# Last stage of a GNN and mixture-of-experts kernel: expert work of the superblock just routed moved into the routing step

## The chip, the cores and the metric

One core of a Trainium2 chip runs the whole program. The metric is device time in microseconds (us), the median of several executions. TensorE is called PE here, VectorE DVE, ScalarE ACT, GpSimd POOL and SyncE SP. Each engine works through its own instruction stream in order and waits on semaphores where it needs another one's result.

## The reference

12,500 nodes with 256 features in f32 and 212,500 weighted edges, sorted by target, go through one graph layer and one mixture-of-experts layer, both with a residual. The first half of the program (layer norm, the sort of edges into blocks, the first sum over edges, batch norm) is not touched. The last stage computes the second sum over edges and the experts:

```python
out = _spmm_plus_eye(rows, cols, vals, out @ W2)     # second sum over edges; x = x + that
...
logits = tokens.astype(jnp.float32) @ router_w.astype(jnp.float32).T
probs = jax.nn.softmax(logits, axis=-1)
rw, re = jax.lax.top_k(probs, TOP_K)                 # TOP_K = 2 of 8 experts
...
for e in range(E):                                   # every expert for every token
    h = jax.nn.gelu(tokens @ w1[e] + b1[e], approximate=False)
    y = h @ w2[e] + b2[e]
    out = out + combine[:, e:e + 1] * y
```

All eight experts are computed for all tokens, and the combine weight is zero for those not chosen, so the amount of work does not depend on the data.

## The kernel before

**Tiles.** Nodes lie in 100 blocks of 125 rows. The last stage takes them in 27 superblocks (`SBL`, `NL` = 27): 23 of four blocks and, at the end, four of two blocks. I call the first full and the second half superblocks. They are numbered from 0; superblocks 0 to 22 are full and 23 to 26 half.

**The three kinds of work in the last stage.**

- *Chunks.* The edges of a block come in 16 main chunks of 128 gathered rows and one tail chunk. POOL gathers a main chunk by an indirect DMA (L1569), up to `GRL` = 20 chunks ahead. ACT scales the gathered rows by the edge weight (L1633, L1636), DVE builds the one-hot selection (L1605) and, for half of the chunks, the low part (L1616), both `LEAD` = 8 chunks ahead of PE. PE multiplies selection by rows: half of the chunks ("whole" ones) in f32 in L1655, the others in two fp32r terms, L1657 and L1659. DVE takes a finished block out of PSUM (L1904).
- *Routing* of a superblock, the generator `first`. It is a chain that goes to and fro between engines, cut by `yield` into seven parts: PE transposes the superblock's sums (tr, L1704), ACT copies them (L1814), PE multiplies by `W2s` (z, L1712), DVE adds (L1916) and normalizes (L1921 to L1934, with a square root on ACT, L1821), PE transposes (tt, L1723), ACT and DVE copy and split (L1832, L1833, L1947), PE makes the logits (lg, L1730), DVE picks the two experts and their weights (L1958 to L1979, with a tanh on ACT, L1842), PE transposes the weights (ct, L1739), ACT copies (L1850), PE adds the second bias (b2, L1745), DVE adds it (L1986).
- *Expert units.* `up(i, ex)` is the first matrix of expert `ex` for superblock `i`: 12 matmuls of 500 columns (250 in a half superblock) in two halves (L1764); ACT applies the gelu (L1863) and copies (L1868); DVE subtracts the low part (L2000). `down(i, ex)` is the second matrix: six matmuls of 256 columns for each block (L1785), and DVE adds the weighted result (L2016). One unit is the `up` of the next expert and the `down` of this one.

**Order.** `moe_order` writes the order of all this work, and PE, ACT and DVE each run it with their own `chunks`, `first`, `up` and `down`, so the three streams have the same order. It has 29 steps, t = 0 to 28. In step t the chunks of superblock t are summed, superblock t-1 is routed, and the eight units of superblock t-2 are done. Before, each unit is `up` of the next expert, then one part of the routing (`next(nxt)`), then `down`; so one whole unit stands between two parts of the routing. The chunks are dealt out evenly: each place with a `tick()` lets through its share of the step's 68 chunks (34 in a half superblock; `todo` over `step_ticks(t)`).

**Other queues.** POOL gathers chunks in order, with no part in `moe_order`; it waits only until one of its 20 buffers is free. SP loads the rows of a superblock and stores the finished ones (`sp_last`).

Of the kernel before, what the change touches and what calls it, by code (L numbers as in the profile page):

```python
# [67 lines left out]
SBL = SBS  # L68
NL = len(SBL)
ROWS = {3: 0, 7: 4, 11: 8, 14: 12, 18: 15, 21: 19, NS - 1: 22}  # L70
NEXP = 8
# [99 lines left out]
    return NEXP * pairs_last(i) + ex * (SBL[i][1] // 2)  # L171


def step_ticks(t):

    n = 7 + SBL[t - 1][1] if 1 <= t <= NL else 0
    return max(1, n + (NEXP * (4 + SBL[t - 2][1]) if t >= 2 else 0))


def moe_order(chunks, first, up, down, end):  # L180

    flow, todo, ticks, at = [iter(())], [0], [1], [0, 0]

    def tick():
        at[0] += 1
        while at[1] < todo[0] * at[0] // ticks[0]:
            at[1] += 1
            next(flow[0], None)
    for t in range(NL + 2):
        flow[0] = chunks(t) if t < NL else iter(())  # L190
        todo[0], ticks[0] = (KC * SBL[t][1] if t < NL else 0), step_ticks(t)
        at[:] = [0, 0]
        nxt = first(t - 1, tick) if 1 <= t <= NL else iter(())
        if t >= 2:
            i = t - 2
            if i == 0:
                up(i, 0, tick)
            for ex in range(NEXP):
                if ex + 1 < NEXP:
                    up(i, ex + 1, tick)  # L200
                elif i + 1 < NL:
                    up(i + 1, 0, tick)
                next(nxt, None)
                down(i, ex, tick)
            for _ in nxt:
                pass
            end(i)
        for _ in nxt:
            pass
        for _ in flow[0]:  # L210
            pass


def build(nc, x, src, dst, ew, W1, W2, gamma, beta, rw, w1, b1, w2, b2, out, force=None):
# [13 lines left out]
    with ExitStack() as ctx:  # L228
# [1457 lines left out]
        def pe_last(e, B, gathered):  # L1686
# [84 lines left out]
            def down(i, ex, tick):  # L1771
# [4 lines left out]
                for h in range(0, n, 2):  # L1776
# [3 lines left out]
                    for j in range(h, h + 2):  # L1780
# [7 lines left out]
                        if j > h:  # L1788
                            m.then_inc(l2s, 1)
                        tick()  # L1790
            moe_order(chunks, first, up, down, nothing)

        def act_last(e, B, gathered):
# [76 lines left out]
            def down(i, ex, tick):  # L1870
                for j in range(SBL[i][1]):
                    tick()
            moe_order(chunks, first, up, down, nothing)

        def dve_last(e, B, own, gathered):
# [126 lines left out]
            def down(i, ex, tick):  # L2002
# [6 lines left out]
                for h in range(0, n, 2):  # L2009
# [4 lines left out]
                    for j in range(h, h + 2):  # L2014
                        a = Zs[:, j * F:(j + 1) * F]
                        e.scalar_tensor_tensor(a, psum[4 + q % 2][0:R, (j - h) * F:(j - h + 1) * F], C[:, 8 * j + ex:8 * j + ex + 1], a,  # L2016
                                               ALU.mult, ALU.add).then_inc(moe, 1)
            moe_order(chunks, first, up, down, nothing)


# [503 lines left out]
```

## Time and profile before

| what | us |
|---|---|
| median of 3 executions | 4179.66 (4177.39 to 4181.29) |
| the profiled execution, its own time | 4164.97 |
| its span in the profile | 4163.2 |
| last stage: first gather to end | 1980.4 to 4163.2 |
| busy over the whole span: PE, DVE, ACT, POOL | 3659.8, 3389.0, 2996.6, 2743.1 |

The last stage takes the second half of the span. I cut it into steps at the first tr transposition of each superblock (L1704), which stands near the start of its step on PE: the cut of superblock i begins step i+1. Matmuls are pipelined and their ends are modelled in the trace, so I read PE by the starts of its instructions rather than by its busy share. A row of a timeline gives start, duration, engine, line and operation, and in brackets the idle time before it and what ended it.

### The profile page before, as it was taken

Reading aid. Unit: us, or ns where it says so; the run is one execution under the profiler, and the core shown is the slowest. Engines: PE = TensorE matmul, PEld = TensorE weight load, DVE = VectorE, ACT = ScalarE, POOL = GpSimd, SP = SyncE. Lnnn points to the kernel's source line nnn. Section 1 sums busy time; section 2 is a strip of 40 time slices with the busy share of each in tenths; the row PEclk is TensorE's granted clock in tenths of the full one; section 3 lists DMA queues with packets and bytes.
Section 4 is the critical chain, followed back from the end, with each engine's and each line's share of the span. In section 5 each row is a group of like instructions: output and inputs, shape, how many; then the busy total and the mean of one; then the engine's idle time right before and its main releaser. Section 6 shows DMA issues by size and latency. Waiting matters only on the chain.

```text
span 4163.2 us, 84350 instructions
## 1 busy us (share of the span) xinstructions
PE 3659.8 (88%) x26914; PEld 3244.6 (78%) x26914; DVE 3389.0 (81%) x9530; ACT 2996.6 (72%) x6463; POOL 2743.1 (66%) x2961
## 2 busy tenths in 40 slices
PE   1588888888879999898669999999999999999999
PEld 1588888888867777777358888888888888888888
DVE  8799999998958888888558887787778788878776
ACT  2699998898967777777446766666676667666665
POOL 0377676676756665664677777777777777777651
PEclk9999999999989999999669999999999999999999
DMA  8788888888778898986744444444444444444331
GB/s 234 270 319 324 317 332 314 316 319 312 294 279 311 304 321 297 312 308 219 210 120 119 124 118 129 119 123 119 129 123 119 127 121 124 119 129 118 110 100 38
DMA packets 308794, 857.93 MB, mean 206 GB/s; under 512 B 47937, under 2 KB 133018, under 8 KB 305852
## 3 DMA queue, kind: packets, MB, share of 16 engines
q0 software_dynamic: 140032, 442.58, 31.9%
q1 hardware_dynamic: 166148, 396.53, 29.6%
q10 hardware_dynamic: 2172, 13.35, 0.9%
q8 instruction: 226, 3.70, 0.4%
q14 instruction: 216, 1.77, 0.1%
HBM read 545.71 MB, written 306.56 MB: 205 GB/s over the span
## 4 chain that ended last, share of the span: by engine, by line
PE 46%; DVE 22%; DMA 12%; ACT 7%; issue 7%; POOL 5%; SPq 0%; ACTq 0%; DVEq 0%; POOLq 0%
PE ps L1785 10%; PE ps L1764 9%; PE ps L1655 6%; DMA msgd<-A,tabT 5%; POOL G L1569 4%; PE ps L1483 4%; DMA G<-h,tabT 3%; DVE S L1429 3%; DVE low L1433 2%; ACT A L978 2%; PE ps L1214 2%; PE ps L1712 2%; DMA L<-msgd 2%; DVE A L791 2%; DVE OHP L784 2%
## 5 line engine op out<-in xcount | busy, mean ns | idle before, releaser
L1569 POOL DMA_INDIRECT G<-h,tabT x1440 | 1400.7, 973 | 517.2 <-issue 368.7
L1029 POOL DMA_INDIRECT msgd<-A,tabT x432 | 536.0, 1241 | 292.1 <-ACT A L978 156.5
L978 ACT ACTIVATE A<-ps,A 128x256 f32<-128x256 f32 x1728 | 690.8, 513 | 48.0 <-PE ps L913 45.8
L1636 ACT ACTIVATE gH<-G,tabT 128x256 fp32r<-128x256 f32 x720 | 363.1, 504 | 266.7 <-DMA G<-h,tabT 258.3
L1633 ACT ACTIVATE G<-G,tabT 128x256 f32<-128x256 f32 x720 | 362.9, 504 | 245.4 <-DMA G<-h,tabT 244.0
L912 PE MATMUL ps<-winH,DT 128*128 128x256 f32 x1728 | 473.0, 306 | 27.5 <-issue 17.8
L1616 DVE SCALAR_TENSOR_TENSOR gL<-G,tabT,gH 128x256 fp32r<-128x256 f32 x720 | 342.9, 478 | 161.2 <-ACT gH L1636 155.9
L1655 PE MATMUL ps<-G,s 128*125 128x256 f32 x1440 | 454.8, 399 | 19.9 <-ACT G L1633 15.5
L913 PE MATMUL ps<-winL,DT 128*128 128x256 f32 x1728 | 435.6, 284 | 0.0
L1605 DVE TENSOR_SCALAR s<-tabT 128x125 fp32r<-128x125 f32 x1600 | 434.2, 334 | 0.0
L2016 DVE SCALAR_TENSOR_TENSOR X<-ps,X 125x256 f32<-125x256 f32 x800 | 347.6, 477 | 20.6 <-PE ps L1785 19.8
L912 PEld LDWEIGHTS ps<-winH,DT 128*128 128x128 f32 x1728 | 332.9, 193 | 36.2 <-issue 26.1
L1863 ACT ACTIVATE ps<-ps,b1T 128x500 f32<-128x500 f32 (+1 forms) x432 | 263.2, 609 | 98.4 <-PE ps L1764 96.0
L913 PEld LDWEIGHTS ps<-winL,DT 128*128 128x128 f32 x1728 | 333.9, 193 | 0.0
L1408 POOL TENSOR_TENSOR low<-L,mH 128x256 fp32r<-128x256 f32 x267 | 223.7, 838 | 161.5 <-issue 131.6
L968 ACT ACTIVATE DT<-ps,tabT 128x512 fp32r<-128x512 f32 x432 | 319.7, 740 | 4.1 <-DMA h<-A 4.1
L1410 POOL COPY tabT<-L 128x12 f32<-128x12 f32 x400 | 228.2, 586 | 131.0 <-DVE S L1429 69.9
L1429 DVE TENSOR_SCALAR S<-gap,L 128x125 fp32r<-128x125 f32 x1068 | 289.1, 331 | 26.7 <-DMA L<-msgd 26.7
L1374 ACT ACTIVATE mH<-L 128x1024 fp32r<-128x1024 f32 x267 | 268.6, 1045 | 45.3 <-DMA L<-msgd 44.5
L1655 PEld LDWEIGHTS ps<-G,s 128*125 128x125 f32 x1440 | 247.0, 195 | 56.9 <-issue 28.2
L1657 PE MATMUL ps<-gH,s 128*125 128x256 f32 x800 | 261.3, 327 | 33.6 <-ACT gH L1636 17.2
L1433 DVE TENSOR_TENSOR low<-L,mH 128x768 fp32r<-128x768 f32 x267 | 265.4, 994 | 11.2 <-ACT mH L1374 11.1
(334 smaller groups left out, 10768.0 us busy)
## 6 DMA issues: line engine op xcount, KB each, us to landing
L<-msgd SPq DMA_DIRECT2D x400, 520.0 KB, 5.7
A<-sbd SPq DMA_DIRECT2D x54, 861.0 KB, 6.8
msgd<-A SPq DMA_DIRECT2D x100, 325.0 KB
G<-h,tabT POOLq DMA_INDIRECT x1440, 2.8
winR<-h SPq DMA_DIRECT2D x108, 128.0 KB
A<-in_x SPq DMA_DIRECT2D x10, 1120.0 KB
h<-A ACTq DMA_DIRECT2D x10, 1120.0 KB
acc<-h SPq DMA_DIRECT2D x10, 1120.0 KB
```

Source lines behind the costliest of these rows:

```text
L912: e.matmul(o, d_, winH[g % 3][:, :], start=True, stop=False)
L913: m = e.matmul(o, d_, winL[g % 3][:, :], start=False, stop=True)
L978: e.activation(M[:, n, 0:F], psum[4 + v % 4][:, (n % 2) * F:(n % 2 + 1) * F], ACT.Identity, scale=M[:, n, F + 2:F + 3]).then_inc(evc, 1)
L1029: e.indirect_dma_start(msgd, bass.IndirectOffsetOnAxis(ap=idxI[g % 4][:, t:t + 1], axis=0), msg[g % 3][:, t * 4 * RW:(t + 1) * 4 * RW], No ...
L1429: m = e.tensor_scalar(S3[:, k, :].rearrange("p (a b) -> p a b", b=5), B.iota, L3[:, k, F + 1:F + 2], None, ALU.is_equal)
L1569: e.indirect_dma_start(B.G[c % GRL], None, of, bass.IndirectOffsetOnAxis(ap=tab3[:, m, 0:1].bitcast(I32), axis=0)).then_inc(gatl[c % GRL], 16)
L1605: h = e.tensor_scalar(S[:, i * R:(i + 1) * R].rearrange("p (a b) -> p a b", b=5), gapL, tab3[:, m + i, 1:2], None, ALU.is_equal)
L1633: e.activation(B.G[c % GRL], B.G[c % GRL], ACT.Identity, scale=w_).then_inc(g_hi, 1)
L1636: e.activation(B.gH[term_of(c)][:, :], B.G[c % GRL], ACT.Identity, scale=w_).then_inc(g_hi, 1)
L1655: m = e.matmul(psum[q][0:R, 0:F], Sc.bitcast(F32), B.G[c % GRL], start=k == 0, stop=False)
L1764: m = e.matmul(psum[2 + q % 2][:, 0:n * R], wt[:, at:at + P], t[:, k * 512:k * 512 + n * R], start=s_ == 0, stop=s_ == 5)
L1785: m = e.matmul(psum[4 + q % 2][0:R, (j - h) * F:(j - h + 1) * F], t[:, k * 512 + j * R:k * 512 + (j + 1) * R], wt[:, at:at + F], start=s_ ...
```

## The change

`ahead(t)` is 0 up to step 3, 1 in steps 4 to 6, 2 in 7 to 9, 3 in 10 to 12 and 4 from step 13 to 26. `step_units(t)` is the list of units of step t: it begins where the step before left off and goes `ahead(t)` experts into superblock t-1, the one that is routed in this very step. So steps 4, 7, 10 and 13 have nine units, step 27 has four, and all others from step 2 on have eight. The routing has to be over before the first `down` of superblock t-1, so its parts are spread over the units of superblock t-2 alone (`own` of them): over eight in step 4, seven in steps 5 to 7, six in 8 to 10, five in 11 to 13 and four from step 14 on, where two parts then stand in each unit with no unit between them. What remains of it is run before the first `down` of the new superblock. The ticks of a step follow the new list of units.

```diff
+def ahead(t):
+    return 0 if t >= NL or t < 4 else min(4, (t - 1) // 3)
+
+def step_units(t):
+    if t < 2:
+        return []
+    a, b = NEXP * (t - 2) + ahead(t - 1), NEXP * (t - 1) + ahead(t)
+    return [(u // NEXP, u % NEXP) for u in range(a, min(b, NEXP * NL))]
...
-    return max(1, n + (NEXP * (4 + SBL[t - 2][1]) if t >= 2 else 0))
+    return max(1, n + sum(4 + SBL[i][1] for i, ex in step_units(t)))
...
-        if t >= 2:
-            i = t - 2
-            if i == 0:
-                up(i, 0, tick)
-            for ex in range(NEXP):
-                if ex + 1 < NEXP:
-                    up(i, ex + 1, tick)
-                elif i + 1 < NL:
-                    up(i + 1, 0, tick)
+        units = step_units(t)
+        own = sum(i == t - 2 for i, ex in units)
+        for n, (i, ex) in enumerate(units):
+            if i == 0 and ex == 0:
+                up(0, 0, tick)
+            if i == t - 1 and ex == 0:
+                for _ in nxt:
+                    pass
+            ni, nx = (i, ex + 1) if ex + 1 < NEXP else (i + 1, 0)
+            if ni < NL:
+                up(ni, nx, tick)
+            for _ in range(NEXP * (n + 1) // own - NEXP * n // own if n < own else 0):
                 next(nxt, None)
-                down(i, ex, tick)
-            for _ in nxt:
-                pass
-            end(i)
+            down(i, ex, tick)
+            if ex == NEXP - 1:
+                end(i)
```

No instruction is added or taken away on any engine; only the order changes, and the same on PE, ACT and DVE. POOL and SP keep their streams.

## Rows read from the trace of the kernel before

**Rows 1.** Windows by step: length, busy by engine, PE clock, DMA share, GB/s.

```profile
core 0: us, PE busy (x) PEld busy (x) DVE busy (x) ACT busy (x) POOL busy (x), PEclk, DMA share, GB/s
2092.90:2183.70 90.80, 61.93 (x234) 48.46 (x235) 49.53 (x167) 45.30 (x93) 68.92 (x71) 0.70 0.45 126
2183.70:2259.90 76.20, 75.34 (x478) 67.66 (x477) 62.65 (x192) 53.61 (x108) 58.05 (x60) 1.00 0.38 111
...
2505.40:3897.40 1392.00, 1344.85 (x8226) 1192.87 (x8225) 1114.92 (x3402) 940.45 (x1892) 1058.75 (x1094) 0.98 0.43 123
...
3897.40:3964.20 66.80, 65.96 (x418) 59.02 (x417) 49.67 (x149) 40.42 (x81) 40.67 (x42) 1.00 0.35 102
3964.20:4022.40 58.20, 58.20 (x389) 53.48 (x388) 45.35 (x133) 37.13 (x79) 30.78 (x32) 1.00 0.30 88
4022.40:4064.80 42.40, 40.01 (x291) 37.09 (x290) 34.67 (x116) 30.83 (x79) 31.15 (x32) 1.00 0.42 122
...
4106.40:4163.20 56.80, 48.39 (x392) 46.62 (x390) 32.58 (x93) 28.44 (x72) 0.00 (x0) 0.98 0.06 16
```

**Rows 2.** Timeline of POOL, a gather in step 22 and the last one.

```profile
3883.43 0.96 POOL L1569 DMA_INDIRECT G<-h,tabT  x1 [0.30 <-issue]
...
4078.71 0.96 POOL L1569 DMA_INDIRECT W1s<-h,tabT  x1 [0.30 <-issue]
```

**Rows 3.** Waits from 2505.4 to 3897.4: us in total, times, longest.

```profile
POOL G L1569 <- issue: 223.9, 735, 0.3
```

**Rows 4.** Timeline of PE: one half unit, and a whole chunk between expert matmuls.

```profile
4132.21 0.40 PE L1764 MATMUL ps<-t1H,w1H 128*128 128x250 f32 x2
...
4135.06 0.39 PE L1764 MATMUL ps<-t1H,w1H 128*128 128x250 f32 x2
...
2504.08 0.59 PE L1655 MATMUL ps<-G,s 128*125 128x256 f32 x2
2504.32 0.57 PE L1764 MATMUL ps<-t1H,w1L 128*128 128x500 f32 x1
2504.73 0.61 PE L1764 MATMUL ps<-t1L,w1H 128*128 128x500 f32 x2
```

**Rows 5.** Timelines of PE, ACT and DVE, step 23: routing of superblock 22 (full).

```profile
3897.41 1.02 PE L1704 MATMUL ps<-ident,X 125*128 125x125 f32 x8
...
3898.97 1.06 ACT L1814 ACTIVATE X<-ps 128x500 f32<-128x500 f32 x2
...
3915.05 0.62 PE L1764 MATMUL ps<-t2L,w1H 128*128 128x500 f32 x2
...
3920.80 1.52 DVE L1934 TENSOR_SCALAR X<-X,small 125x256 f32<-125x256 f32 x4
...
3922.84 1.02 PE L1723 MATMUL ps<-ident,X 125*128 125x125 f32 x8
...
3930.81 1.81 PE L1730 MATMUL ps<-rwT,X 128*125 128x8 f32 x16
...
3935.58 0.18 DVE L1958 COPY X<-ps 125x32 f32<-125x32 f32 x1
...
3939.12 0.20 DVE L1979 TENSOR_TENSOR X<-X 125x32 f32<-125x32 f32 x1
...
3939.66 0.59 PE L1739 MATMUL ps<-ident,X 125*8 125x125 f32 x4
```

**Rows 6.** Timeline of PE: routing of superblock 24 (step 25) and 26 (step 27).

```profile
4043.28 0.94 PE L1730 MATMUL ps<-rwT,X 128*125 128x8 f32 x8
...
4050.54 0.38 PE L1739 MATMUL ps<-ident,X 125*8 125x125 f32 x2 [0.73 <-DVE X L1979]
...
4118.23 0.65 PE L1723 MATMUL ps<-ident,X 125*128 125x125 f32 x4 [1.04 <-DVE X L1934]
...
4122.09 1.04 PE L1730 MATMUL ps<-rwT,X 128*125 128x8 f32 x8 [0.41 <-DVE t1L L1947]
...
4126.54 0.38 PE L1739 MATMUL ps<-ident,X 125*8 125x125 f32 x2 [0.50 <-DVE X L1979]
```

## The prediction, made before the changed kernel was run

> **What bounds the kernel now.** I read the windows by step first, then POOL's timeline, then PE's. The windows show two regimes. From the cut at 2505.4 to the one at 3897.4 there are 17 full steps in 1392.0 us, 81.9 us each [rows 1]. There POOL sets the pace: a gather is 0.96 us long and the next starts after 0.30 us of "issue" [rows 2], so 64 main chunks take 64 x 1.26 = 80.6 us, and with the tail gathers about 82. The waits say the same: 735 of POOL's gathers in this stretch waited for nothing but their own issue, never over 0.3 us [rows 3]. PE follows. What PE can do by itself is seen in step 2, cut at 2183.7: there gathers had piled up in the 20 buffers, and the step with all its 68 chunks, one routing and eight units took 76.2 us [rows 1]. PE thus has some 5.7 us to spare in a full step, though its busy share (1344.85 of 1392.0) hides it. A second reading gives more: step 24 has 34 chunks, a half routing and eight full units, takes 58.2 us with PE busy throughout [rows 1], and 34 chunks more at 0.33 us (below) and half a routing, about 5 us, make 74.4. The spare time is 5.7 to 7.5; I use 6.6.
>
> From step 23 on it is the other way round. A half superblock needs only 32 gathers, 40.3 us, but steps 23 and 24 take 66.8 and 58.2, and after the last gather at 4078.71 [rows 2] there are still 84 us of work. In this tail, from 3897.4 to 4163.2, the order on PE decides. So the change can win in the tail what it puts into PE's spare time before it, and it loses wherever it makes PE wait: all of it in the tail, and what exceeds the spare time before that.
>
> **The prices.** A half unit takes PE from 4132.21 to 4135.06, 2.85 us [rows 4]; a full unit has twice the columns or blocks, 5.7. A split chunk is two matmuls of 0.12 us. A whole chunk is 0.24, from 2504.08 to 2504.32, and the fp32r matmul behind it takes 0.41 to the next start where two of its kind otherwise take 0.46 together [rows 4], 0.18 more. On average a chunk costs (0.24 + 0.42) / 2 = 0.33 us.
>
> **What is moved.** Nothing is added, so the work of PE, DVE and ACT is the same in sum; SP's and POOL's queues keep their order, and SP's stores come no later in it. Four full units leave the tail: step 24 has four full and four half units in place of eight full ones, and step 27 four half ones in place of eight, which is 4 x (5.7 - 2.85) + 4 x 2.85 = 22.8 us less from step 23 on. They go into steps 4, 7, 10 and 13 as ninth units, 5.7 us each, under the 6.6 us that PE has to spare while POOL gathers. If nothing else happened, the gain would be 22.8 us.
>
> **What the routing loses.** The routing is a chain between engines. Before, one whole unit (5.7 us and some eight chunks, 2.6 us) covers each link. From step 14 on two parts stand in one unit, and three links lose that cover. I take each from the routing of superblock 22 in step 23, where PE is the bound and no gather is late [rows 5].
>
> *tr to z.* The transposes end at 3898.43 and ACT's copies at 3900.03. One chunk covers 0.3 of these 1.6 us: PE waits 1.3.
>
> *The normalization to tt.* The unit's `up` ends on PE at 3915.67. DVE has first to wait for the gelu and the copy of that half on ACT and to do its subtraction, as its stream has the same order, and then it normalizes, until 3922.32; PE's tt could start there and did at 3922.84, since a whole unit lay between. That is 6.7 us after the `up`. In the new order only four ticks lie between, 1.3 us of chunks in a full step and 0.6 in step 23: PE waits 5.4 or 6.1.
>
> *lg to ct.* The logits end at 3932.62, the expert weights are ready at 3939.32, 6.7 us later, and ct follows at 3939.66. Three ticks, 1.0 us of chunks (0.5 in step 23), are left as cover, which makes a wait of 5.7 (6.2). Of the 6.7 us, DVE's own chain is 3.7 (3935.58 to 3939.32); the 3.0 ahead of it is the lag of the gelu and of DVE's subtraction for the unit before. PE waited at tt a moment ago, so ACT and DVE may have caught up; the lag is 0 to 3.0, I take 1.5, and the wait is 4.2 (4.7).
>
> A full step from 14 on then has 1.3 + 5.4 + 4.2 = 10.9 us of new waits, 9.4 to 12.4 by the bounds. What is late next is PE's whole stream: it is in order, and the chunks behind the waiting tt or ct wait with it, though gathered.
>
> In steps 8 to 10 only the normalization and tt share a unit (5.4), in steps 11 to 13 only lg and ct of the two long links (4.2); the fourth to eighth steps lose nothing.
>
> In half steps [rows 6]: in step 27, tt already waits 1.04 us for DVE with a unit between, so a unit less is 2.85 more; ct started 3.5 us after the logits (4122.09 + 0.94) and had waited 0.50, so 3.0 more; tr to z has copies half as wide, about 0.9. Sum 6.8. In step 25, ct comes 6.3 us after the logits (4043.28 + 0.94) with 0.73 of waiting; two chunks stay as cover, so 6.3 - 0.7 - 0.7 = 4.9 more, and with the same catching up 3.9. With 2.9 for tt and 0.9 for tr that is 7.7; I take it for steps 24, 25 and 26.
>
> **The sum**, against the profiled execution (4164.97):
> Steps 14 to 22: 9 x (10.9 - 6.6) = 39. PE becomes the bound there and POOL waits for buffers.
> Steps 8 to 13: in 8, 9, 11 and 12 the wait is hidden in the spare time. Step 10 has 5.4 + 5.7 - 6.6 = 4.5 too much, step 13 has 4.2 + 5.7 - 6.6 = 3.3: 8.
> Tail: step 23 has 1.3 + 6.1 + 4.7 = 12.1, steps 24 to 26 have 23.1, step 27 has 6.8, together 42; less the 22.8: 19.
> 39 + 8 + 19 = 66 us slower, 4231 for the profiled execution. The median of the runs shown is 14.7 us above that execution, so I forecast 4246. With the low bounds (9.4 us of waits, 7.5 to spare, and ct 1.5 less in step 23 and 1.0 in 24 to 26, 37 in the tail) it is 17 + 5 + 14 = 36, with the high ones (12.4, 5.7, 46 in the tail) 60 + 11 + 23 = 94: 4216 to 4274.
>
> **Rivals.**
> *Faster: the waits fit in.* If ACT and DVE, with fewer experts between, reach the chain earlier, the links shrink. The point is where the three waits of a full step stay under 6.6 us and those of the five tail steps under 22.8 in all, 4.6 each. Then the gain stays: with half of it eaten, -10, 4170; 4157 at the most. For it speaks that part of each link is lag and not work; against it that DVE's own chain (3.7 us to ct) and the gelu ahead of the normalization stay, and that PE in step 27 waits on two of the links already with a unit as cover [rows 6]. The Trainium skill, Perfetto Trace Analysis, section "Optimization Strategy", says that where the most contended engine changes over time, interleaving the regimes may pay. By that rule alone the 22.8 us would be won, 4157; the rows agree that there are two regimes.
>
> *Paid in the tail alone.* The waits before step 23 vanish in PE's spare time, because PE then catches up in the four units without routing; only the 19 of the tail remain: 4199.
>
> *The clock falls in the waits.* While PE starved in step 1, the granted clock was 0.70 on average, and in the gather-bound stretch it is 0.98 against 1.00 in step 2 [rows 1]. So short stretches at the lower level, 1.2 GHz in place of 2.4, follow PE's small waits even now: 2% below full is 4% of 81.9 us, 3.3 us a step at half speed, which loses 1.6. If each of the two long waits brings one more such stretch, it is 3.3 us more in each of 14 steps, 46 in all: 4293. The Trainium skill, TensorE: Matmul & The Clock Gate, section "HAM oscillation", tells of this: pauses between bursts of matmuls drop the clock, and every next burst starts slow. That speaks against the change; the 0.70 of step 1 agrees, and whether waits of 5 us are enough no row here shows.
>
> **How the numbers follow.** Forecast 0.62, faster 0.16, tail alone 0.12, clock 0.10. The range should leave out two in ten at most: it begins at 4168, under the forecast's and the tail's cases and at the middle of the faster one, and ends at 4298, past the clock's. A measurement of this kernel tells 0.2%, 8.4 us, from no change. The faster case lies partly within that, so faster gets 0.14; same 0.07, with a small share of the tail's case; slower 0.79.
>
> **What would show it.** In the changed kernel, from step 14 on: PE idle before tt (L1723) and before ct (L1739), put down to DVE's L1934 and L1979, of 4 to 6 us each in every step; full steps of 84 to 88 us; POOL's gathers waiting for PE in steps 14 to 22. Right about the gain: the stretch from the routing of superblock 26 to the end is some 11 us shorter less the new waits. Wrong: full steps of 82 us with POOL issuing without a break, or waits at tt and ct of 1 or 2 us; then the time is below 4180. A clock near 0.95 in steps 14 to 22 would speak for the last rival.

## The result, and the profile after

| | us |
|---|---|
| before, in the same set of runs | 4179.86 median of 4 (4177.39 to 4181.29) |
| after | 4315.95 median of 4 (4311.76 to 4327.35) |
| ratio | 1.034, interval 1.032 to 1.036: slower, by 136 us |
| profiled execution after, its own time and its span | 4313.72 and 4312.0 |

The direction was the one forecast. The size was not: 136 us against 66, and 4316 lies outside the range of 4168 to 4298. The two spans differ by 4312.0 - 4163.2 = 148.8. The profiled execution of before was 14.7 us under the first median and that of after is 2 us under its own, which is the difference between 148.8 and 136. In the working below all comparisons are between spans.

Line numbers after are those of before plus 15: tr L1719, z L1727, the normalization's last line L1949, tt L1738, lg L1745, the last line of the expert weights L1994, ct L1754, b2 L1760, `up` L1779, `down` L1800, gather L1584.

First the windows by step, which answer to [rows 1]; the columns are the same (length, busy by engine, PE clock, DMA share, GB/s). Again a cut is the first tr of a superblock.

```profile
core 0: us, PE busy (x) PEld busy (x) DVE busy (x) ACT busy (x) POOL busy (x), PEclk, DMA share, GB/s
2186.40:2839.00 652.60, 633.05 (x3939) 567.45 (x3938) 528.99 (x1608) 442.42 (x896) 496.61 (x513) 0.99 0.44 123
2839.00:3188.10 349.10, 329.66 (x2011) 297.55 (x2010) 269.25 (x814) 218.34 (x455) 256.62 (x264) 0.95 0.42 118
...
3188.10:4015.00 826.90, 733.58 (x4354) 657.52 (x4353) 596.81 (x1798) 481.92 (x1001) 561.17 (x579) 0.93 0.39 109
4015.00:4098.50 83.50, 72.23 (x420) 64.52 (x418) 52.70 (x154) 41.58 (x82) 33.07 (x35) 0.90 0.25 69
4098.50:4158.10 59.60, 50.44 (x340) 46.80 (x339) 38.79 (x120) 33.46 (x78) 30.78 (x32) 0.94 0.29 85
...
4256.10:4312.00 55.90, 41.23 (x296) 39.39 (x294) 26.21 (x77) 22.74 (x56) 0.00 (x0) 0.88 0.04 11
```

The same stretches of the kernel before, for the steps that [rows 1] gives only in one piece:

```profile
2183.70:2833.50 649.80, 628.77 (x3867) 558.49 (x3866) 522.32 (x1596) 439.50 (x885) 494.69 (x510) 0.99 0.43 122
2833.50:3160.90 327.40, 317.53 (x1938) 282.44 (x1937) 263.34 (x803) 222.12 (x448) 248.79 (x259) 0.98 0.43 123
3160.90:3897.40 736.50, 710.50 (x4354) 630.18 (x4353) 589.50 (x1799) 497.73 (x1001) 560.14 (x579) 0.99 0.43 123
...
3897.40:4163.20 265.80, 252.22 (x1771) 232.76 (x1769) 192.81 (x586) 163.48 (x374) 113.77 (x117) 1.00 0.27 77
```

The 148.8 us are spread like this:

| steps | before | after | difference | forecast |
|---|---|---|---|---|
| up to the cut that begins step 2 | 2183.7 | 2186.4 | +2.7 | 0 |
| 2 to 9 | 649.8 | 652.6 | +2.8 | 0 |
| 10 to 13 | 327.4 | 349.1 | +21.7 | 8 |
| 14 to 22 | 736.5 | 826.9 | +90.4 | 39 |
| 23 to the end | 265.8 | 297.0 | +31.2 | 19 |

The loss sits where it was expected, and every part of it is larger. A step from 14 to 22 takes 826.9 / 9 = 91.9 us in place of 81.8, and the granted clock is 0.93 in place of 0.99.

The waits of steps 14 to 22 (us in total, times, longest):

```profile
POOL G L1584 <- issue: 116.4, 381, 0.6
...
POOL G L1584 <- PE ps L1670: 102.5, 85, 4.9
...
PE ps L1738 <- DVE X L1949: 56.2, 9, 6.5
PE ps L1754 <- DVE X L1994: 30.0, 9, 3.3
PE ps L1727 <- ACT X L1829: 7.1, 9, 0.8
```

In [rows 3] the gathers that waited for their issue did so for 0.3 us at most, and in steps 14 to 22 of the kernel before, those put down to PE waited no longer either:

```profile
POOL G L1569 <- PE ps L1655: 14.9, 49, 0.3
```

Now 85 of them wait 102.5 us for PE to give a buffer back, one of them 4.9: PE sets the pace. And PE waits three times in each step, at the three links that the prediction named: tt 56.2 / 9 = 6.2 us, ct 3.3 and z 0.8, in all 10.4 us a step. In the tail, from 4015.0, the same three lines stand:

```profile
PE ps L1738 <- DVE X L1949: 21.3, 5, 6.5
PE ps L1754 <- DVE X L1994: 15.2, 5, 4.3
PE ps L1727 <- ACT X L1829: 4.8, 5, 1.1
```

One step shows what such a wait does beyond its own length. First PE's timeline in step 16, at the wait for tt and the wait for ct, then windows of PE before, in and behind them (in the second fence the last three columns are PE clock, DMA share, GB/s):

```profile
3377.44 0.40 PE L1800 MATMUL ps<-w2L,h1H 128*125 128x256 f32 x2
3377.68 0.40 PE L1800 MATMUL ps<-w2H,h1L 128*125 128x256 f32 x2
...
3392.04 1.93 PE L1738 MATMUL ps<-ident,X 125*128 125x125 f32 x8 [6.23 <-DVE X L1949]
...
3395.05 0.63 PE L1800 MATMUL ps<-w2L,h2H 128*125 128x256 f32 x2
3395.48 0.63 PE L1800 MATMUL ps<-w2H,h2L 128*125 128x256 f32 x2
...
3409.73 0.99 PE L1754 MATMUL ps<-ident,X 125*8 125x125 f32 x4 [3.34 <-DVE X L1994]
3410.95 0.63 PE L1800 MATMUL ps<-w2L,h1H 128*125 128x256 f32 x2
3411.38 0.63 PE L1800 MATMUL ps<-w2H,h1L 128*125 128x256 f32 x2
```

```profile
3374.00:3385.00 11.00, 11.00 (x68) 9.97 (x67) 7.17 (x20) 3.72 (x10) 8.45 (x9) 1.00 0.38 109
...
3392.00:3398.00 6.00, 5.96 (x29) 5.77 (x30) 1.82 (x6) 4.82 (x11) 1.91 (x2) 0.57 0.13 41
3398.50:3406.00 7.50, 7.50 (x50) 6.80 (x49) 6.56 (x22) 5.55 (x10) 5.02 (x6) 1.00 0.56 147
...
3409.70:3413.00 3.30, 3.27 (x14) 2.85 (x15) 1.72 (x6) 2.23 (x6) 0.00 (x0) 0.50 0.12 40
```

Ahead of the wait two pairs of the same `down` matmul start 0.24 us apart. Behind it they start 0.43 us apart, and the granted clock of the six microseconds behind tt is 0.57 and of the 3.3 us behind ct 0.50: mostly 1.2 GHz in place of 2.4. So PE comes back from both long waits of this step at about half speed for some microseconds. The wait costs twice, once while PE stands still and once behind it.

What POOL does in the same stretch:

```profile
3390.29 0.95 POOL L1584 DMA_INDIRECT W1s<-h,tabT  x1 [0.30 <-issue]
3395.10 0.95 POOL L1584 DMA_INDIRECT W1s<-h,tabT  x1 [3.86 <-PE ps L1670]
```

All 20 buffers are full when PE waits, and POOL has to stop for 3.86 us. That is the turn of the bound within one step.

### The profile page after: what moved, and what is told of

Same layout as the page of the kernel before. It is cut to its first block and busy times, and to the rows that moved or that the text cites. A ratio compares the mean times of both kernels' runs of the same rounds, so it can differ in the third digit from the quotient of the medians.

```text
span 4312.0 us, 84342 instructions
## 1 busy us (share of the span) xinstructions
PE 3700.6 (86%) x26914; PEld 3298.1 (76%) x26914; DVE 3398.0 (79%) x9530; ACT 2971.0 (69%) x6463; POOL 2735.0 (63%) x2961
## 5 line engine op out<-in xcount | busy, mean ns | idle before, releaser
L1584 POOL DMA_INDIRECT G<-h,tabT x1440 | 1402.7, 974 | 637.0 <-issue 360.4
L1670 PE MATMUL ps<-G,s 128*125 128x256 f32 x1440 | 463.5, 405 | 14.9 <-ACT G L1648 14.5
L1631 DVE SCALAR_TENSOR_TENSOR gL<-G,tabT,gH 128x256 fp32r<-128x256 f32 x720 | 342.6, 477 | 112.4 <-ACT gH L1651 102.5
```

Source lines behind the costliest of these rows:

```text
L1584: e.indirect_dma_start(B.G[c % GRL], None, of, bass.IndirectOffsetOnAxis(ap=tab3[:, m, 0:1].bitcast(I32), axis=0)).then_inc(gatl[c % GRL], 16)
L1631: e.scalar_tensor_tensor(B.gL[term_of(c)][:, :], B.G[c % GRL], tab3[:, m, 2:3], B.gH[term_of(c)][:, :].bitcast(F32), ALU.mult, ALU.subtrac ...
L1670: m = e.matmul(psum[q][0:R, 0:F], Sc.bitcast(F32), B.G[c % GRL], start=k == 0, stop=False)
```

## The experiments

The theory after the result: (a) the units that change places cost nothing by themselves; the loss is the waits of PE at tt and ct, since two parts of the routing share a unit; (b) they cost more than forecast because the spare time per step is smaller than 6.6 us and because the clock falls behind the waits. Rivals: the early units themselves cost, the gathers still set the pace, or only one of the two reasons in (b) is true.

### Crowded routing without early units

The kernel before, with two parts of the routing in each of the first four units:

```diff
-                next(nxt, None)
+                for _ in range(2 if ex < 4 else 0):
+                    next(nxt, None)
```

> The kernel before with its eight own units in each step, but with two parts of the routing in each of the first four units, as the changed kernel has them from step 14 on. No unit is moved. Chain theory (the routing's links lose their cover, PE waits at tt and ct and its clock falls behind each wait): every full step from 2 to 22 is as long as the changed kernel's steps 14 to 22, about 92 us in place of 82, and the tail loses some 45, so about 4180 + 21 x 10 + 45 = 4435. Rival (the units done early are what costs, by the hand-over between two superblocks inside a step): no unit is early, so 4180.

Measured: 4436.10, ratio 1.063 (1.061 to 1.065). Here all steps from 2 to 22 are crowded; the window of twenty of them:

```profile
2273.60:4115.20 1841.60, 1634.94 (x9679) 1466.30 (x9678) 1328.73 (x4003) 1072.96 (x2226) 1248.08 (x1286) 0.93 0.39 109
```

They take 1841.6 / 20 = 92.1 us each at a clock of 0.93, the same as the crowded steps of the change. No unit is early here, so the crowding alone makes the whole loss of a step.

### Early units without the crowding

The change, with up to four units early as before, but the parts dealt so that a unit stands between normalization and tt and between lg and ct. What shares a unit is tr, z and the normalization, and ct and b2:

```diff
+PARTS = {8: [1] * 8, 7: [1] * 6 + [2], 6: [1, 2, 1, 1, 1, 2], 5: [1, 2, 1, 1, 3], 4: [3, 1, 1, 3]}
...
-            for _ in range(NEXP * (n + 1) // own - NEXP * n // own if n < own else 0):
+            for _ in range(PARTS[own][n] if n < own else 0):
```

> The changed kernel with the same early units, but the parts of the routing dealt out another way: with four own units, tr, z and the normalization in the first, tt in the second, lg in the third, ct and b2 in the fourth, so that a whole unit again stands between normalization and tt, between tt and lg and between lg and ct; with six and five own units in the same spirit. Chain theory: only the short links tr to z (0.8 us) and ct to b2 (about 1.3 us) wait, steps 14 to 22 return to 82 us, the clock to 0.98, and the 22.8 us of the tail are won less some 8: about 4165. Rival (early units cost by themselves): it stays near 4316.

Measured: 4169.78, ratio 0.9996 (0.9985 to 1.0007). The loss of 3.4% is gone. Steps 14 to 22 are back at the pace of the gathers, and the tail is shorter than before's:

```profile
3166.40:3903.10 736.70, 719.86 (x4354) 644.82 (x4353) 588.31 (x1799) 483.16 (x1001) 560.90 (x578) 0.96 0.44 122
3903.10:4159.90 256.80, 237.12 (x1627) 219.26 (x1625) 181.41 (x562) 153.81 (x357) 111.71 (x115) 0.96 0.26 76
```

The two kernels together settle (a). The gain did not come out in full: the tail is 265.8 - 256.8 = 9.0 us shorter, not 22.8. Part of the rest are two short links that are uncovered now, tr to z and ct to b2; PE's largest waits in this tail:

```profile
PE ps L1763 <- ACT X L1868: 6.7, 5, 1.8
PE ps L1730 <- ACT X L1832: 4.8, 5, 1.1
```

(b2 is L1763 and z L1730 here.) These 11.5 us stand against the 13.8 that are missing; the rest is not taken apart, and the clock of this tail is 0.96 against 1.00 before. And the 9.0 are lost again in steps 10 to 13, which take 337.7 us here against 327.4 before.

### Only one unit early, or two

`min(4, ...)` in `ahead` becomes `min(1, ...)`, all else as in the change. With seven units of the superblock's own left, no two parts of a long link share one:

```diff
-    return 0 if t >= NL or t < 4 else min(4, (t - 1) // 3)
+    return 0 if t >= NL or t < 4 else min(1, (t - 1) // 3)
```

> The changed kernel with at most one unit ahead (from step 4 to 26), so that seven own units carry the routing and every long link keeps a unit as cover. Chain theory: no new wait, and one full unit less in step 24 and one half unit less in step 27, 2.85 us each: 4180 - 6 = 4174. Rival (early units cost by themselves, a quarter of 136 us for each): 4214.

Measured: 4165.78, ratio 0.9982 (0.9971 to 0.9992), 4172.29 for before in this set. That is 6.5 us by the medians and 7.5 by the ratio, where a quarter of 22.8 is 5.7. In the profiled execution the tail is 265.8 - 260.9 = 4.9 us shorter, so the gain that the prediction saw in the tail is real:

```profile
3902.90:4163.80 260.90, 247.03 (x1734) 228.02 (x1734) 190.68 (x582) 159.66 (x367) 113.36 (x117) 0.99 0.26 75
```

With `min(2, ...)`, and the parts dealt by the change's own formula, normalization and tt share a unit and lg and ct do not:

> The changed kernel with at most two units ahead: from step 8 on six own units carry the routing, and only the normalization and tt share a unit. One long wait of 6.2 us with a clock that falls behind it (2.4 us) against 5.7 us of spare time: about 2 us too much in each of the 15 steps from 8 to 22, 30; the tail loses 6 + 2 in step 23 and some 5 in each of the four after it, less the 11.4 us that two units bring: 4180 + 30 + 17 = 4227. If the spare time hides one wait whole and the clock is no part: 4180 + 8.

Measured: 4205.26, ratio 1.009 (1.006 to 1.011), so 33 us slower, between the 47 and the 8 of the two theories. Steps 9 to 22 (before 81.9 us each), and PE's waits in them:

```profile
2752.40:3922.30 1169.90, 1098.69 (x6775) 996.38 (x6774) 918.41 (x2802) 750.09 (x1559) 878.59 (x908) 0.97 0.43 121
```

```profile
PE ps L1738 <- DVE X L1949: 71.2, 14, 5.4
```

There is one wait a step, 71.2 / 14 = 5.1 us. By the 6.6 us that I took as spare it should vanish and the steps stay at 81.9. They take 1169.9 / 14 = 83.6, 1.7 longer. This is not the spare time alone: with the 4.2 us measured next, the wait would make 0.9 of the 1.7, and the rest stands beside a clock of 0.97 in place of 0.98.

### How much PE can spare

The kernel before without the gather of every fourth main chunk from superblock 2 on, so that POOL no longer sets the pace. Such a chunk is computed with what its buffer held, so all PE work is in place, but the sum over edges is not the reference's:

```diff
+        def skipped(c):
+            return c >= 2 * SB * KM and c % 4 == 2
...
         def landed(c):
+            while skipped(c):
+                c -= GRL
...
+                if skipped(c):
+                    return
                 of = h2 if c >= FIRST[3] else h2[0:HPH[sum(c >= x for x in FIRST) - 1] * R, :]
```

> The kernel before without the gather of every fourth main chunk from superblock 2 on; such a chunk is computed with what its buffer held, so the sum over edges is not the reference's, while PE, DVE and ACT do all they did. POOL then needs 48 x 1.26 = 60 us a step and cannot set the pace. It measures the spare time of PE by itself, the term that I set at 6.6 us: the runs so far say 5.0 (full steps of 76.9 us, about 4172 - 20 x 5.0 = 4072), the forecast says 6.6 (75.3 us, 4040).

Measured: 4081.43, ratio 0.979 (0.977 to 0.981). The same 17 steps as in [rows 1]:

```profile
2489.30:3809.80 1320.50, 1320.50 (x8226) 1193.69 (x8225) 1112.27 (x3401) 902.23 (x1893) 804.75 (x823) 0.98 0.37 103
```

PE is busy throughout, with the same 8226 matmuls, and needs 1320.5 / 17 = 77.7 us for a step. The spare time is 81.9 - 77.7 = 4.2 us. The tail of this run takes 265.8 us (3809.8 to 4075.6), as long as with all gathers: there they set no part of the pace. The same edit in the change:

> The same gathers left out in the changed kernel. Chain theory: steps 14 to 22 wait for the routing and not for gathers, so they stay at 92.1 us; only steps 3 to 9 get shorter, by up to 5 us each: 4316 - 35 = 4281. Rival (POOL's gathers still set a part of the pace in the crowded steps): the steps fall by 3 us or more, under 4260.

Measured: 4302.06, ratio 1.032 (1.030 to 1.034).

```profile
3181.50:4008.40 826.90, 733.99 (x4354) 658.01 (x4353) 596.63 (x1798) 481.87 (x1001) 430.28 (x436) 0.93 0.31 87
```

Steps 14 to 22 take 826.9 us, to the tenth what they take with all gathers. In the crowded steps the gathers set no part of the pace. The two profiled spans differ by 4312.0 - 4305.4 = 6.6 us, and these lie ahead of step 14 (its cut is at 3181.5 against 3188.1). The 35 us that the expectation took off steps 3 to 9 did not come. Steps 2 to 9 take 641.7 us here, against 652.6 in the change and 619.3 in the kernel before with the same gathers left out; two ninth units (11.4) and the two waits at tt in steps 8 and 9 (10.1) are nearly all of the difference of 22.4.

An earlier run for the same question, the kernel before, gathered 64 rows in place of 128 from superblock 2 on, so half of the edges are left out of the sum. It did not free PE from the gathers:

```diff
-                e.indirect_dma_start(B.G[c % GRL], None, of, bass.IndirectOffsetOnAxis(ap=tab3[:, m, 0:1].bitcast(I32), axis=0)
+                H_ = 64 if c >= 2 * SB * KM else P
+                e.indirect_dma_start(B.G[c % GRL][0:H_], None, of, bass.IndirectOffsetOnAxis(ap=tab3[0:H_, m, 0:1].bitcast(I32), axis=0)
```

> The kernel before with gathers of 64 rows in place of 128 from superblock 2 on; the other rows of each chunk keep what the buffer held, so half of the edges are left out of the sum, and everything else runs as it was. It measures what a full step takes when POOL does not set the pace. Spare time of 5.7 us (from step 2): full steps of 76.2 us and 4180 - 20 x 5.7 = 4066; of 7.5 us (from step 24): 74.4 us and 4030. If a gather costs the same with half the rows: 82 us and 4180.

Measured: 4116.55, ratio 0.987 (0.984 to 0.989). None of the times fits, since a gather hardly got shorter:

```profile
3307.66 0.91 POOL L1570 DMA_INDIRECT G<-h,tabT  x1 [0.30 <-issue]
```

It is 0.91 + 0.30 us in place of 0.96 + 0.30 [rows 2], and POOL still sets the pace: no gather in the 17 full steps waits longer than 0.3 us, and the steps (2498.8 to 3846.0) take 79.2 us each. For PE's own pace this run gives only an upper bound of 79.2.

### The clock, by itself

The change, with PE kept busy in the two long waits: idle matmuls (a result that is overwritten) stand right ahead of the waits for tt and ct from superblock 13 on.

```diff
+            def fill(i, name, n):
+                if i >= 13:
+                    if name == "tt":
+                        e.wait_ge(d2_x1, pairs_last(i) + SBL[i][1] // 2)
+                    for _ in range(n):
+                        e.matmul(bank(i, name)[0:R, 0:F], B.zT[:, 0:R], W2s[:, 0, :], start=True, stop=True)
...
+                fill(i, "tt", 22 if n == 4 else 12)
                 e.wait_ge(d2_t, i + 1)
...
+                fill(i, "ct", 10 if n == 4 else 6)
                 e.wait_ge(rt_c, i + 1)
```

> The changed kernel with idle matmuls on PE ahead of the waits for tt and for ct, from the routing of superblock 13 on: 22 and 10 matmuls of 256 columns in a full superblock (4.8 and 2.2 us at 0.216 us each, 12 and 6 in a half one), into the PSUM bank that is written next. They are shorter than the waits of 6.2 and 3.3 us, so the waits' ends do not move, but PE is busy in them. The results of these matmuls are thrown away. If the fallen clock behind the waits costs what the trace says (9.7 us of a step's PE work at half level, 4.9 us lost), steps 14 to 22 go from 92.1 to about 87.5 us and the clock from 0.93 to 0.98 or more: 4316 - 9 x 4.6 - 15 = 4260. If the clock is no part of it, 4316; if the idle matmuls are in the way, more.

Measured: 4310.93, ratio 1.033 (1.032 to 1.035), no better than the change. The timeline says why; one filling ahead of tt:

```profile
3383.03 9.66 PE L1707 MATMUL ps<-W2s,X 128*125 128x256 f32 x44
```

22 matmuls stand as 44 passes and take 9.66 us, where the wait was 6.2. The filling was too long by 3 us and put tt off, so the run says nothing on the clock. With 12 and 6 matmuls (7 and 3 in half superblocks):

```diff
-                fill(i, "tt", 22 if n == 4 else 12)
+                fill(i, "tt", 12 if n == 4 else 7)
...
-                fill(i, "ct", 10 if n == 4 else 6)
+                fill(i, "ct", 6 if n == 4 else 3)
```

> As the kernel with idle matmuls, but with 12 and 6 of them (7 and 3 in a half superblock): the run before showed that an f32 matmul of 256 columns takes two passes, 0.43 us, so that 22 of them took 9.5 us and put tt off by some 3 us, and 10 took 4.5 us ahead of ct. 12 take 5.2 us and 6 take 2.6, under the waits of 6.2 and 3.3 us. Clock theory: steps 14 to 22 go from 92.1 to 87.3 us (4.9 us were lost at the lower clock), the tail loses some 15 less, 4316 - 9 x 4.8 - 15 = 4258. Rival (the lower clock lies beside waits that are there anyway): 4316.

Measured: 4279.58, ratio 1.025 (1.023 to 1.028), 36 us under the change, where 58 were expected. Steps 14 to 22, the tail, one filling of each kind, and PE's waits in steps 14 to 22:

```profile
3185.60:3987.90 802.30, 767.34 (x4678) 683.64 (x4676) 595.93 (x1798) 481.31 (x1001) 560.19 (x579) 1.00 0.40 113
3987.90:4275.60 287.70, 260.39 (x1743) 238.80 (x1741) 182.96 (x562) 155.77 (x357) 106.25 (x110) 0.97 0.23 65
```

```profile
3378.19 5.34 PE L1707 MATMUL ps<-W2s,X 128*125 128x256 f32 x24
...
3396.40 2.75 PE L1707 MATMUL ps<-W2s,X 128*125 128x256 f32 x12
```

```profile
PE ps L1763 <- DVE X L2003: 18.5, 9, 2.2
PE ps L1746 <- DVE X L1958: 9.3, 9, 1.3
PE ps L1734 <- ACT X L1838: 7.1, 9, 0.8
```

The clock is 1.00 again and a step takes 802.3 / 9 = 89.1 us, 2.8 less than the change, although PE does 8.1 us of idle work in it (5.34 + 2.75). Its waits are now (18.5 + 9.3 + 7.1) / 9 = 3.9. So PE's own work in a step is 89.1 - 8.1 - 3.9 = 77.1 us. In the change it is 91.9 - 10.4 = 81.5. The difference, 4.4 us a step, is what the lower clock makes of the same work. That not all of it comes back (2.8) has its place in the rows too: at ct, filling and wait together are 2.75 + 18.5 / 9 = 4.8 us, 1.5 more than the 3.3 of the change, as a faster PE reaches ct earlier than DVE has the weights.

### Two units early with the links kept

`min(2, ...)` together with `PARTS`:

> At most two units ahead, with six own units dealt out so that each of the three long links keeps a unit (tr; z and the normalization; tt; lg; ct; b2). Chain theory: no long wait, the 11.4 us of the tail are won less about 2: 4170 against 4180 for the kernel before in the earlier set, a ratio of 0.998. Rival (with early units the tail's order costs what they bring, as in the kernel with four ahead and its links kept): ratio 1.000.

Measured: 4162.96, ratio 0.9974 (0.9963 to 0.9985). It is 0.26% under the kernel before and has the lowest ratio of the kernels that do the whole computation, though its interval overlaps that of one unit early (0.9971 to 0.9992). Its tail:

```profile
3913.60:4163.60 250.00, 238.01 (x1699) 221.92 (x1697) 187.44 (x575) 159.13 (x367) 116.07 (x119) 0.99 0.28 80
```

That is 15.8 us shorter than before. Steps 10 to 22 of this execution are 10.9 us longer (1074.8 against 1063.9), and POOL's gathers there are longer by 11.2 us in sum (820.1 for 837 of them against 808.9 for 838); why is not shown. With three:

> At most three units ahead with five own units dealt out as tr; z and the normalization; tt; lg; ct and b2. It asks how far the tail can be relieved when the long links are kept. Two units gave a ratio of 0.9974, four 0.9996. Chain theory: ct to b2 loses its unit here, about 1.3 us in each of the five tail steps and the clock behind it, 10 in all, against 5.7 us more gain than with two units: 0.998 to 0.999. If the short link costs nothing: 0.996.

Measured: 4171.12, ratio 1.0001 (0.9992 to 1.001). The third unit brings nothing. With five or four own units ct and b2 share one, and with six they do not, so the short wait at b2 is a likely reason, which is not shown; I have not tried a dealing that keeps this link with three units early.

## Why the prediction was right about the direction and wrong about the size

**What bounds the kernel.** Right. Gathers set the pace up to step 22, and PE sets it in the tail: taking gathers away shortens the kernel before by 2.1% and leaves its tail at 265.8 us, and one early unit without crowding makes the tail 4.9 us shorter.

**The links that lose their cover.** Right in place, and nearly in sum. For a full step I had 1.3 (z) + 5.4 (tt) + 4.2 (ct) = 10.9 us, and the rows after show 0.8 + 6.2 + 3.3 = 10.4. In the tail I had 42 and the rows show 21.3 + 15.2 + 4.8 = 41.3, of which 2.8 stood at tt and ct before (1.0 and 1.8). I had worked them out link by link from the routing of superblock 22 [rows 5], as the time from PE's last matmul to DVE's result, less the chunks between. That ACT and DVE may catch up during the first wait, and so ct waits less than its full 5.7, was right as well, and it was more than I took: a lag of 1.5 us before DVE turns to the logits, where in step 16 PE's last logits matmul starts at 3405.1 and DVE's first instruction on the logits at 3405.4 already.

**The spare time.** Wrong, and the first of the two steps that failed: "The spare time is 5.7 to 7.5; I use 6.6." It is 4.2. The lower end came from step 2, read as a step "with all its 68 chunks". It is not: it holds 478 matmul records [rows 1], against 8226 / 17 = 484 on average later. The difference is in the chunks. A whole chunk is two passes at L1655, and between the cuts of step 2 stand 60 of them, against 64 in a later step:

```profile
2184.00:2260.00 76.00, 18.00 (x60) 9.96 (x60) 1.00 0.39 112
3326.00:3407.00 81.00, 19.21 (x64) 10.88 (x64) 0.98 0.43 122
```

So 60 main chunks were summed there and not 64. By 484 / 478 the 76.2 would be 77.2, near to the 77.7 measured, and step 2 ran at a clock of 1.00 where the later steps have 0.98. The upper end was put together from step 24 and estimated prices, and I took the middle of the two, away from the only step that was measured whole. In nine steps, 2.4 us too much make 22; in steps 10 and 13, with a ninth unit each, another 2.4 a step, and the waits of 8, 9, 11 and 12 are no longer hidden. Two early units show it too: one wait of 5.1 us made the steps 1.7 longer, where I had called such steps free.

**The clock.** Wrong, and the second step that failed. The forecast held it at nothing, and the rival that had it, "the clock falls in the waits", had a chance of 0.10 and is what happened, at 0.93 where I named 0.95. Its price was 3.3 us a step; the filled kernel shows 4.4 of PE's work, of which 2.8 come back with the clock. A row for it was there, the 0.70 of step 1 [rows 1]; I had read it for the rival's price and then not for its probability. The 0.98 of the gather-bound stretch, which I had put down to PE's small waits, does not need them. The kernel with fewer gathers has 0.98 as well, and PE waits for nothing in those 17 steps. In twelve of them a stretch at the lower level begins right behind the b2 matmuls, and ten of the twelve such stretches in the kernel before stand there too. In this step of the run with fewer gathers the two groups of b2 start at 3557.39 and 3558.88 (the last three columns as above):

```profile
3557.30:3560.50 3.20, 3.20 (x14) 2.11 (x14) 3.15 (x9) 3.17 (x8) 2.29 (x4) 1.00 0.36 101
3560.50:3564.10 3.60, 3.60 (x19) 3.60 (x18) 2.15 (x6) 0.23 (x1) 1.55 (x2) 0.53 0.37 109
```

So the working of the rival's price was wrong, though its mechanism was at work behind the long waits. The rule that I had set beside it (the Trainium skill, TensorE: Matmul & The Clock Gate, section "HAM oscillation") speaks of pauses between bursts after which the next burst starts slow. The rows agree: 0.57 and 0.50 behind waits of 6.2 and 3.3 us, and here the pauses come from a dependency between engines.

**The sum, made again.** Steps 14 to 22: 10.4 of waits less 4.2 of spare time are 6.2, and the measured excess is 826.9 / 9 - 81.9 = 10.0; the remaining 3.8 is near the clock's 4.4, so 9 x 10 = 90 against the 39 forecast. Tail: 41.3 of waits less 22.8 gained are 18.5, near the 19 forecast, but that agreement is partly luck, as PE already waited 7.0 us in this tail before. The new waits are 34.3, and of the measured 31.2 the other 31.2 - 34.3 + 22.8 = 19.7 stand beside clocks of 0.88 to 0.94: PE's busy time fell by 3.2 us only (252.2 to 249.0). The short filling, which brings the tail's clock to 0.97, gets 297.0 - 287.7 = 9.3 of them back. Steps 10 to 13: PE needs 4 x 77.7 for its work and 11.4 for two ninth units, 322.2; one wait at tt of 5 us and three at ct of 4.7, by the rows below, make 341.5, and the measured 349.1 leaves 7.6, at a clock of 0.95. PE's waits in the change from 2733, late in step 8, to the cut of step 14:

```profile
PE ps L1754 <- DVE X L1994: 14.0, 3, 4.8
PE ps L1738 <- DVE X L1949: 10.5, 2, 5.4
```

**What was to show it.** The waits at tt and ct are there, put down to the lines named, with 6.2 and 3.3 us near the 4 to 6 expected, and POOL waits for PE. Full steps take 92 us and not 84 to 88, by the two steps above. The stretch from the routing of superblock 26 to the end was to be 11 us shorter less its waits; it is 55.9 against 56.8 [rows 1], at a clock of 0.88.

**The other rivals.** "The waits fit in" falls: three waits of 10.4 against 4.2. "Paid in the tail alone" falls with it. The rule of interleaving the regimes (the Trainium skill, Perfetto Trace Analysis, section "Optimization Strategy") would have given 4157. The runs with one unit early and with two and the links kept, at 0.9982 and 0.9974 of before, agree in a small way; with three and four and the long links kept nothing was gained, and with four and the links crowded 3.4% was lost.

**What stays open.** Why three and four early units with the long links kept gain nothing over two. For four, the rows show where it goes. In steps 14 to 22 PE waits 16.8 us at b2 and z, and 719.9 busy and 16.8 waiting are the whole 736.7: at a clock of 0.96 PE has nothing left to catch up with. In steps 10 to 13 POOL gathers on without a pause, 264 times in place of 259, which is 5 x 1.26 = 6.3 of the 10.3 us lost, so PE falls behind by five gathers; the other 4.0 are longer gathers (257.6 us for 264, against 248.8 for 259). In the tail the waits of 11.5 us at b2 and z are seen. No run here removes these short waits and keeps four units early.

## What to carry to other kernels

Work between two links of a chain that goes to and fro between engines is their cover. Before moving it, list for each link how long the other engine needs and what PE still has to do meanwhile, and set the sum against the spare time of PE measured whole: take away what bounds the kernel (here a part of the gathers) and time the rest, rather than adding it up from unlike steps. And price a wait of PE of some microseconds above its own length, as the work behind it runs at half speed at first: here 10.4 us of waits a step cost 4.4 more.

## What the runs showed of the hardware that I had not expected

- A gather of 64 rows costs POOL nearly what one of 128 rows costs, 0.91 against 0.96 us, with 0.30 of issue both times.
- An f32 matmul of 256 columns is two passes: 12 of them took 5.34 us at a granted clock of 1.00, 0.44 each, where an fp32r one of this size takes 0.12 to the next start. My whole chunk of 0.24 us with an fp32r matmul behind it that seemed 0.18 dearer was one pass with the second one hidden in the matmul behind. The sum for a chunk was not touched by that.
- Idle matmuls in a wait bring the clock back: 0.93 to 1.00 in steps 14 to 22, and 36 us of the program's time, although they are 8.1 us of work a step.
